# Six chained layers in eight groups: one program without a barrier between groups, in place of nine programs with one

### Which function is being tuned?

```python
x = x + _L0_xattn_ref(_layernorm(x), ctx_1024, ctx_1024, ...)   # 16 heads, each on a strided share of the context
x = x + _L0_attn_ref(_layernorm(x), ...)     # causal, scores = -distance of 3-d positions
x = x + _L0_ffn_ref(_layernorm(x), ...)      # shared expert + 2 of 8 experts chosen for each row
x = x + _L1_xattn_ref(_layernorm(x), ctx_1024, ...)  # causal attention, attention to the context, MLP, three norms
x = x + _L1_attn_ref(_layernorm(x), ...)     # differential attention, then an MLP
x = x + _L1_ffn_ref(_layernorm(x), ...)      # product keys: top 16 of 64 twice, top 16 of their sums
```

### Which lines change?

The nine programs become one block. Each engine runs one loop over all groups, and the string of steps is used again for every iteration: the "f" steps belong to group k, the "b" and "s" steps to group k - 1. A counter's name now carries the group, and waits on DMA semaphores have the counts of the earlier groups added. The clearing and the barrier happen once, after the last group. x has three buffers in place of two. The x loads move from the program's start into SyncE's front stream. Waits are written out where the barrier had ordered things: for the buffers that the loads overwrite, for the output stores of the previous group, and for GpSimd's inverse deviation.

```diff
-ORDER = (
+PERIOD = (
     "bbbfbbfbfbbfbbfbfbfbfbfbfbfbffbfbfbbfbbffbfbffbfbbfbbfbffbfbbbfbbbffbfbbbffbbffbbbffbbbffffbbbbf"
     "bfbffbbbffbfbbsffsfsbfsssbbssbsbfsssbbsfsfsbbsbbbsbssfsfsbbbbbfbffffbbbfbbbbbbbbbbbbbbbbfbbb"
 )
+LEAD = 0
+def order():
+    for k in range(G + 2):
+        b = 0
+        for s in PERIOD:
+            g = k if s == "f" else k - 1
+            if s == "b":
+                g -= b < LEAD
+                b += 1
+            if 0 <= g < G:
+                yield s, g
...
-        x_even = tiles("xA")
+        xs3 = [tiles("x%d" % i) for i in range(3)]
...
+        def follow(chains):
+            made = {}
+            for s, g in order():
+                if (s, g) not in made:
+                    made[s, g] = chains(g)["fbs".index(s)]()
+                next(made[s, g])
...
                     rows = bass.ds(g * P, P)
-                    if "f" in streams:
-                        for t in range(T):
-                            sp.dma_start(xA[:, t, :], dram["x"][rows, t * D:(t + 1) * D]).then_inc(x_in[t], 16)
-
                     def front():
...
+                        for t in range(T):
+                            sp.dma_start(xA[:, t, :], dram["x"][rows, t * D:(t + 1) * D]).then_inc(x_in[t], 16)
+                        if g:
+                            sp.wait_ge(pe_done, PE1["down", NBLK - 1])
                         context(0)
                         context(1)
...
                     def back():
+                        if g:
+                            sp.wait_ge(vec_done, V1["x6", T - 1])
+                        else:
+                            sp.wait_ge(pe_done, PE["cmat", KT - 1])
                         context(0)
                         context(1)
                         rows_of(0)
                         rows_of(1)
...
-                        if g >= 2:
-                            v.wait_ge(out_done, 16 * T * (g - 1))
+                        if g:
+                            v.wait_ge(out_done, 16 * T * g)
+                        v.wait_ge(pool_done, O["y0", "rstd"])
                         vv.scalar_tensor_tensor(mrB, mvY[:, :, 0], -1.0, rstdY, ALU.mult, ALU.mult).then_inc(vec_done, V.step("y0", "mr"))
...
-            if "f" in streams:
-                nc.gpsimd.dma_reset(range(sent.num, got.num + 1))
-            nc.gpsimd.sem_clear(range(first, last + 1))
-            nc.all_engine_barrier()
-
-        group(0, "f")
-        for g in range(1, G):
-            group(g, "fbs")
-        group(G, "bs")
+        nc.gpsimd.dma_reset(range(sent.num, got.num + 1))
+        nc.gpsimd.sem_clear(range(first, last + 1))
+        nc.all_engine_barrier()
```

More of the change, by code:

```diff
@@ L54 @@
 BIG = 4096.0
+LOADS = [len([n for n in range(NBLK + 1) if n % 3 == i]) for i in range(3)]
+BLOCKS = [len([b for b in range(NBLK) if b % 2 == i]) for i in range(2)]
 class Steps:
@@ L70, in __getitem__, with __init__, step, n @@
         return self.marks.get(name if isinstance(name, tuple) else (name,), 1)
+class Of:
+    def __init__(self, steps, g):
+        self.steps, self.g = steps, g
+    def step(self, *name):
+        return self.steps.step(*((self.g,) + name if name else ()))
+    def __getitem__(self, name):
+        return self.steps[(self.g,) + (name if isinstance(name, tuple) else (name,))]
+    @property
+    def n(self):
+        return self.steps.n
 EARLY = ("wq0", "wk0", "wv0", "wo0", "bq0", "bk0", "bv0", "wo1", "bv1", "lqk", "ident", "headmask")
@@ L95 @@
 )
-def order(streams):
-    return [s for s in ORDER if s in streams]
+LEAD = 0
[9 more added lines that the diff above has]
+                yield s, g
 def build(nc, marks, dram):
@@ L148, in build @@
         down2 = sb("down2", (HID // P) * D)
-        x_odd, xnB = tiles("xB"), tiles("xnB")
+        xnB = tiles("xnB")
         aTB = sb("aTB", KT * 512).rearrange("p (k n) -> p k n", k=KT)
@@ L321, in span, with names_of, wait_scaled_of @@
             return slice(tt[0], tt[-1] + 1)
[L323 to L331, removed]
+        counts = [Steps(marks.setdefault(e, {})) for e in "pvao"]
+        def names_of(g):
+            return [Of(c, g) for c in counts]
+        def follow(chains):
[4 more added lines that the diff above has]
+                next(made[s, g])
+        def wait_scaled_of(V, A):
             def wait_scaled(e, tag, t):
@@ L338, in wait_scaled, with _, chains @@
                     e.wait_ge(act_done, A[tag, t])
-            with nc.Block() as block:
-                @block.sync
-                def _(sp):
+            return wait_scaled
+        with nc.Block() as block:
+            @block.sync
+            def _(sp):
+                def chains(g):
+                    PE, V, A, O = names_of(g)
+                    PE1, V1, A1, O1 = names_of(g - 1)
+                    wait_scaled = wait_scaled_of(V, A)
+                    xA = xB = xs3[g % 3]
                     rows = bass.ds(g * P, P)
-                    if "f" in streams:
-                        for t in range(T):
-                            sp.dma_start(xA[:, t, :], dram["x"][rows, t * D:(t + 1) * D]).then_inc(x_in[t], 16)
                     def front():
@@ L377, in block_out @@
                             sp.dma_start(ys[b * P:(b + 1) * P, :], yb[:, b % 2, :]).then_inc(yb_out[b % 2], 16)
+                        for t in range(T):
+                            sp.dma_start(xA[:, t, :], dram["x"][rows, t * D:(t + 1) * D]).then_inc(x_in[t], 16)
+                        if g:
+                            sp.wait_ge(pe_done, PE1["down", NBLK - 1])
                         context(0)
                         context(1)
-                        if streams == "f":
+                        if g == 0:
                             late_weights()
@@ L400, in front @@
                         yield
-                        sp.wait_ge(sent, 16 * T * NPICK)
+                        sp.wait_ge(sent, 16 * T * NPICK * (g + 1))
                         block_rows(0)
@@ L422, in back @@
                     def back():
-                        grows = bass.ds((g - 1) * P, P)
+                        grows = bass.ds(g * P, P)
                         def context(t):
@@ L436, in back @@
                         rows_of(1)
-                        sp.dma_start(ctxL[0:BT], dram["ctxL"][bass.ds((g - 1) * BT, BT), :].rearrange(
+                        sp.dma_start(ctxL[0:BT], dram["ctxL"][bass.ds(g * BT, BT), :].rearrange(
                             "p (t d) -> p t d", t=T)).then_inc(ctxl_in, 16)
@@ L456, in relay_in @@
                         def relay_in(t):
-                            sp.wait_ge(qk_out[t], 16)
+                            sp.wait_ge(qk_out[t], 16 * (g + 1))
                             for c, cols, landed in ((1, k_cols, k_in[t]), (0, sbuf[:, 0:1024], q_in)):
@@ L486, in side, with _, chains @@
                             yield
[L488 to L493, removed]
+                    return front, back, side
+                follow(chains)
+                sp.wait_ge(out_done, 16 * T * G)
+            @block.gpsimd
+            def _(pool):
+                def chains(g):
+                    PE, V, A, O = names_of(g)
+                    PE1, V1, A1, O1 = names_of(g - 1)
+                    wait_scaled = wait_scaled_of(V, A)
+                    xA = xB = xs3[g % 3]
                     def add(tag, t, out, a, b):
@@ L546, in front @@
                             yield
-                        pool.wait_ge(yb_out[0], 16 * ((NBLK + 1) // 2))
-                        pool.wait_ge(yb_out[1], 16 * (NBLK // 2))
+                        pool.wait_ge(yb_out[0], 16 * ((NBLK + 1) // 2) * (g + 1))
+                        pool.wait_ge(yb_out[1], 16 * (NBLK // 2) * (g + 1))
                         for t in range(T):
@@ L683, in side, with _, chains @@
                         yield
-                    run(front(), back(), side())
-                @block.tensor
-                def _(pe):
+                    return front, back, side
+                follow(chains)
+            @block.tensor
+            def _(pe):
+                def chains(g):
+                    PE, V, A, O = names_of(g)
+                    PE1, V1, A1, O1 = names_of(g - 1)
+                    wait_scaled = wait_scaled_of(V, A)
+                    xA = xB = xs3[g % 3]
                     mm, tr = nc.tensor.matmul, nc.tensor.transpose
@@ L742, in front @@
                                 t = i
-                                pe.wait_ge(ctxA_in[t % 2], 16 * (t // 2 + 1))
+                                pe.wait_ge(ctxA_in[t % 2], 16 * (g * HALF + t // 2 + 1))
                                 if t == 0:
@@ L873, in shared @@
                             if f == 0:
-                                pe.wait_ge(gu_in[0], 16)
+                                pe.wait_ge(gu_in[0], 16 * (g * LOADS[0] + 1))
                             if f >= 2:
@@ L885, in shared_down @@
                             if half == 0:
-                                pe.wait_ge(dn_in[0], 16)
```

(53 more changed lines are left out.)

### What does the profiler show before the change?

The page is one execution under the profiler, slowest core; times in us unless marked ns, Lnnn a source line. Parts: engine busy times, 40 slices in busy tenths (PEclk is TensorE's granted clock), DMA queues, the critical chain, the costliest instruction groups (busy, mean ns, idle before and its releaser), DMA issues. The chain is left out here.

```text
span 3171.4 us, 47836 instructions
## 1 busy us (share of the span) xinstructions
PE 2484.6 (78%) x16640; PEld 1847.6 (58%) x16640; DVE 1834.5 (58%) x7158; ACT 871.2 (27%) x1947; POOL 903.9 (29%) x1124
## 2 busy tenths in 40 slices
PE   5796899768895889958997698958899589976644
PEld 3584568545774558735685457745587356853432
DVE  2413556755658548574567556585575755674457
ACT  1212232223422233222422224222242224222211
POOL 0102124322234223241143222431332412433052
PEclk8797999879997899968998789978999699996767
DMA  6175136240642326241362405524253323623100
GB/s 238 37 279 193 67 114 225 67 164 27 201 161 101 133 83 210 95 149 60 119 220 67 164 27 180 183 77 157 75 195 115 133 79 117 222 67 110 27 0 7
DMA packets 215071, 392.33 MB, mean 124 GB/s; under 512 B 83728, under 2 KB 167952, under 8 KB 189616
## 3 DMA queue, kind: packets, MB, share of 16 engines
q1 hardware_dynamic: 208688, 372.49, 34.3%
q0 software_dynamic: 6144, 16.79, 1.6%
HBM read 350.55 MB, written 38.67 MB: 123 GB/s over the span
## 5 line engine op out<-in xcount | busy, mean ns | idle before, releaser
L916 PE MATMUL ps<-xbT,stream 128*128 128x128 f32 x2560 | 314.1, 276 | 4.1 <-DMA stream<-in_experts 3.3
L916 PEld LDWEIGHTS ps<-xbT,stream 128*128 128x128 f32 x2560 | 303.3, 192 | 17.8 <-DMA stream<-in_experts 9.2
L303 POOL TENSOR_TENSOR hTB<-pb,sbuf 128x2048 f32<-128x2048 f32 x32 | 152.3, 4774 | 379.8 <-DVE pb L1937 379.8
L500 POOL TENSOR_TENSOR rstdB<-veB,mhalf 128x2 f32<-128x2 f32 (+1 forms) x112 | 82.0, 732 | 606.5 <-DVE veB L1519 606.5
L500 POOL TENSOR_TENSOR rstdA<-veA,mhalf 128x3 f32<-128x3 f32 (+1 forms) x32 | 23.2, 725 | 614.8 <-DVE veA L1519 614.8
L1141 PE MATMUL ps<-ident,work 128*50 128x128 f32 x32 | 12.0, 376 | 197.5 <-POOL work L663 176.6
L929 PE MATMUL ps<-stream,hTA 128*128 128x256 f32 x640 | 152.5, 381 | 12.0 <-issue 7.6
L916 PE MATMUL ps<-xbT,ctxA 128*128 128x128 f32 x1280 | 157.7, 276 | 2.2 <-DMA ctxA<-in_experts 2.1
L916 PEld LDWEIGHTS ps<-xbT,ctxA 128*128 128x128 f32 x1280 | 151.4, 192 | 11.8 <-DMA ctxA<-in_experts 5.9
L1329 ACT COPY yb<-ps 128x256 f32<-128x256 f32 x120 | 44.3, 369 | 380.1 <-PE ps L929 380.1
L1165 PE MATMUL ps<-aTB,w1a 128*128 128x256 f32 x512 | 126.6, 391 | 19.3 <-ACT work L1451 17.6
(11 more groups left out here) (315 smaller groups left out, 5774.0 us busy)
## 6 DMA issues: line engine op xcount, KB each, us to landing
stream<-in_experts SPq DMA_DIRECT2D x88, 1024.0 KB, 5.2
stream<-in_experts SPq DMA_DIRECT2D x88, 512.0 KB, 6.0
ctxA<-in_experts SPq DMA_DIRECT2D x40, 1024.0 KB
work<-in_ctxT SPq DMA_DIRECT2D x32, 1028.0 KB, 7.1
hTB<-in_ctxN SPq DMA_DIRECT2D x32, 1024.0 KB, 7.7
down<-in_experts SPq DMA_DIRECT2D x40, 512.0 KB
ctxA<-in_ctxT SPq DMA_DIRECT2D x16, 1024.0 KB, 9.4
stream<-in_ctxT SPq DMA_DIRECT2D x16, 1024.0 KB, 11.7
```

Of the source, the lines that this page charges most:

```text
L303: return e.tensor_tensor(out.rearrange("p (a d h) -> p a d h", a=8, d=16), a.unsqueeze(2).broadcast_to([P, 8, 16, 16]), vals[:, t, :].rear ...
L500: nc.gpsimd.tensor_tensor(out[:, span(tag, p)], ve[:, span(tag, p)], mhalf[:, 0:len(PARTS[tag][p])], ALU.pow).then_inc(pool_done, O.step(t ...
L916: ins = mm(ps[:, 2 * (b % 2) + u, f * P:(f + 1) * P], wu[:, u, k, f * P:(f + 1) * P], xbT[:, b % 2, k, :], start=k == 0, stop=k == KT - 1)
```

### How long did it take before?

| what | value |
|---|---|
| device time, median of 3 runs | 3193.64 us (3188.27 to 3194.11) |
| profiled execution, first to last instruction | 3171.4 us |
| PE (matmul) busy | 2484.6 us, 78% |
| DVE busy | 1834.5 us, 58% |
| POOL busy | 903.9 us, 29% |
| ACT busy | 871.2 us, 27% |
| mean granted TensorE clock | 0.883 of full speed |

### What was predicted before the run?

Boundaries were taken as bound by VectorE's normalisations, the barrier and x's arrival; 24 to 39 us lost at six, about 4 and some 2 won at first and last, net +18 to +33, gave 3217 us, range 3176 to 3238.

### Faster or slower?

Change in run time: +1.3%.

The changed kernel takes 3223.01 us (median of four runs, 3210.72 to 3236.71), against 3190.95 us for the kernel before (median of four, 3169.47 to 3194.11). The ratio is 1.0126, with a 95% interval of 1.0080 to 1.0172: slower by 26 to 55 us (the interval times 3190.95). The time lies inside the forecast range, 6 us above the forecast.

What follows compares the result with a forecast made beforehand.

Steps and rivals of the forecast that it cites:

- small loads stand in line behind large ones: On the DMA queues: x lands in 2.3 us in an empty queue, same-size rows behind an expert's weights in 5.8.
- SyncE goes on where its last output store was issued: At a group boundary: SyncE continues at 648.95, not 651.93, with four context loads of about 1 MB each before x.
- The loss at six boundaries: Between groups, masked scores come 4 to 6.5 us later at each of six boundaries: 24 to 39 us lost.
- The landing: At a group boundary: last x lands near 663 if the queue starts cold, near 660 if its latency overlaps.
- About 4 us won at the first boundary: First boundary: SyncE has nothing to store and loads well ahead, so barrier and x wait go, about 4 us won.
- About 2 us won at the last boundary: Last boundary: no x load there, so some 2 of the barrier's 3.1 us are won.
- The other side: x not held up, eight boundaries win some 30 us, about 3163 us; faster by over 0.2% had chance 0.25.
- TensorE nearly idle at the lower clock at a boundary: Between two groups: TensorE is nearly idle at the lower clock while the kernel waits on a thin chain; no size.
- The sum: Whole kernel: six boundaries' loss less gains at the first and last, net about +18 to +33 us.
- A low clock lasting longer: A low clock that lasts longer may add a little time; no figure given.

### Why was the prediction right, and what it mis-sized?

**The main cause.** The change makes the kernel slower because it moves the four x loads of a group (0.5 MB, needed at once) behind five context loads (4.2 MB, needed later) in SyncE's order. At the second boundary between two groups VectorE then stands 11.76 us for x, and everything behind it in the fixed order of the steps stands too: the stretch from VectorE's first normalisation to the back's first masked scores took 14.36 us in place of 5.00, with 3.43 us of TensorE work in both. With x first again and the barrier still gone the kernel took 3160.85 us, 0.9949 of the kernel before; with the barrier back and only x moved it took 3249.49 us, 1.0226 of it. So the order of loads is worth more than the whole loss, and the rest of the change, the missing barrier with it, is a gain.

**That small loads stand in line behind large ones: right.** It was read from 2.3 us for x in an empty queue against 5.8 us for a block's rows of the same size behind an expert's weights. With about 0, 2.1 and 4.2 MB issued ahead, x took 2.4, 7.1 and 10.8 us to land. The Trainium skill says on its page "DMA: Bandwidth & Descriptors", section "Queues, rings and completion order", that each DMA engine takes the descriptors of one ring in their order; these three figures agree.

**That SyncE goes on where its last output store was issued, with the context loads first: right.** The first context load was issued at 661.13, directly behind the output stores, which ended at 661.09 (652.57 + 8.52). That brings the line of loads forward by the barrier's time, but x is at its end.

**The loss at six boundaries, put at 4 to 6.5 us each: too small, since the work behind the landing was left out.** The distance from the last statistics of the old group to the masked scores grew by 8.59, 8.29, 8.89, 7.66, 8.57 and 8.44 us at the six boundaries of the trace, together 50.4 us in place of 24 to 39. The forecast had the last x landing 11 to 14 us after the first context load is issued, and the scores at that same moment. The landing was put about right, at its upper end: VectorE had x 13.4 to 14.5 us after that issue (675.64 - 661.13 = 14.51 at the second boundary). The step that failed is the next one. In the kernel before, the tiles of x came one after another, and VectorE did the statistics of one before the next was there:

```profile
654.08 0.43 DVE L1482 BATCH_NORM_STATS2 stA<-xA 128x6 f32<-128x256 f32 x1 [1.58 <-DMA xA<-in_x]
...
654.86 0.43 DVE L1482 BATCH_NORM_STATS2 stA<-xA 128x6 f32<-128x256 f32 x1 [0.36 <-DMA xA<-in_x]
...
655.54 0.77 DVE L1482 BATCH_NORM_STATS2 stA<-xA 128x6 f32<-128x256 f32 x2 [0.25 <-DMA xA<-in_x]
```

In the changed kernel it waited once, before the first tile, and had the statistics of all four still to do, so the scores began 1.79 to 1.84 us after x was there (677.43 - 675.64 = 1.79). Six times 1.8 us are 10.8 us, nearly all of the 11.4 us by which the loss exceeds 39.

Over the 14.51 us the DMA engines moved 356 GB/s, about 5.2 MB, though the loads ahead of x and x itself are only 4.7 MB. The window of the changed kernel (length, then busy us of PE, PEld, DVE, ACT, POOL with the number of instructions; granted clock, DMA share, GB/s):

```profile
661.13:675.64 14.51, 3.43 (x12) 2.19 (x12) 0.81 (x4) 2.50 (x6) 3.28 (x5) 0.50 0.96 356
```

Some 0.1 MB of the other 0.4 can be the last output store; the rest must have come mostly from loads issued after x (the front's context from 666.28). The same section of the Trainium skill says that a later descriptor may finish its write before an earlier one. The trace fits that, but doesn't show it: in a nearly empty queue the 128 KB of one x tile took 2.3 us to land, though at 401 GB/s they would be moved in 0.3 us, so later bytes can also have moved between x's last byte and the signal that it had landed.

**About 4 us won at the first boundary, by loading well ahead: wrong, nothing was won there.** The loads did come early, and from the statistics to the scores the boundary was 3.34 us shorter. But the early context loads ran beside the gather of the expert outputs just ahead of it: VectorE went on 6.10 us after the gather's last piece was issued, 2.69 before, and waited 20.8 us for the gather in all, 17.3 before. The two kernels without a barrier that had x ahead of all context loads, and ahead of half of them, also load early there and waited 21.4 and 21.0 us; the one with the barrier kept and only x moved, which doesn't, 17.4. So about 3.5 us were given back.

**About 2 us won at the last boundary: half.** It was 0.93 us shorter, since VectorE waits for the last output store to land as soon as it no longer waits for the barrier.

**The other side, all boundaries won, about 30 us: too large even where x isn't held up.** Without a barrier and with x ahead of the context loads the kernel gained 16 us. From the statistics to the scores its eight boundaries won 14.4 us together, and its gather gave back 4.1. At the second boundary the barrier's 3.10 us became 1.94 us of waiting for the output store, and 1.99 us were won in all (6.61 against 8.60 from the statistics at 648.09 to the scores at 656.69 in the kernel before).

**TensorE nearly idle at the lower clock at a boundary: right of the clock, not of the work.** The granted clock was 0.50 (1.2 GHz) from the first normalisation to the scores in both kernels, but in the kernel before TensorE worked 3.43 of these 5.00 us. The sum doesn't use this.

**The sum: the closeness is partly luck.** By the trace the six boundaries, the first with its gather and the last come to 50.4 - 3.34 + 3.45 - 0.93 = 49.6 us, where 18 to 33 had been put; all three terms were off to the same side. The medians differ by 32 us, and the interval of the ratio is 26 to 55 us. The direction and the cause were foreseen; that forecast and median lie only 6 us apart is not the merit of the terms.

**What stays open.** The traces differ by 63.3 us where the medians differ by 32. Of it 50.4 us are the six boundaries, and 10.7 us stood already at the first normalisation of the first boundary (291.82 against 281.11). At that point the gather had cost 3.5 us and the missing barrier had given back 2.3; the other 9.5 came earlier, in stretches where experts' weights are loaded. At the same point the two kernels that differ from the changed one only in where x stands were 2.7 and 2.8 us later than the kernel before, and the one with the barrier kept and only x moved was 4.5 us later, though its first group is that of the kernel before. So much of the 9.5 us looks like scatter of that execution, which isn't shown. A low clock lasting longer was named as a small term. At the second boundary TensorE, idle for 10.66 us, had its clock back from 0.50 to 1.00 (1.2 to 2.4 GHz) 21.4 us after the first normalisation, 10.3 us before; counted from the masked scores that is 7.0 against 5.3 us, so some 1.7 us more at the lower clock. What this adds can't be told apart: the seven stretches from the scores of one boundary to the statistics of the next changed by -2.6 to +4.3 us each, 5.3 us together.

### What carries over to other kernels?

When a barrier is taken out, list the loads in the order in which the issuing engine will now reach them, and put the small load that is needed first ahead of the large ones that have time: here the place of four loads was worth more than the barrier. At each boundary ask what the next wait behind the barrier is; here the landing of an output store took up 1.94 to 2.34 of its 3.10 us. When a time of landing is forecast, add the work that can only start then: here 1.8 us of statistics at each of six boundaries. And ask what a load that now starts early runs beside; here the wait for a gather grew from 17.3 to 20.8 us.

### What had not been expected of the hardware

In the kernel before, VectorE waited for x up to three times at a boundary, with work on a tile in between; behind 4.2 MB it waited once, 10.7 to 11.8 us, and the work on all four tiles, 1.8 us up to the scores, came after it. When the loads of the next group were issued early, beside an indirect gather, its last piece let VectorE go on 6.10 us after its issue in place of 2.69. And times scatter: 19 runs of one unchanged kernel on one chip lay between 3160.98 and 3192.40 us, 1% apart, twice the gain of 0.5% that x in front brought.
